# A decoder block with attention, a quantised pair of linears and 32 experts: attention of the next batch beside the back half of this one, expert weights in chunks through four slots

## The chip, the cores and the metric

One NeuronCore of a Trainium2 chip runs the whole program in one launch. The metric is the device time of an execution in microseconds (us). The core's engines are TensorE (PE), VectorE (DVE), ScalarE (ACT), GpSimd (POOL) and SyncE (SP). Each executes its own list of instructions in order, and semaphores are all that orders one engine against another. SP only issues transfers.

## The reference

The input `x` is 4 batches of 512 tokens with 512 features. In order, with all weights given:

```python
x1 = x + wo(attention(layernorm(x)))      # 16 heads, causal, one ALiBi slope per head
a  = silu(gate) * up                      # gate, up = halves of quant_linear(layernorm(x1), fside[b])
x2 = x1 + quant_linear(a, ctx_1024[b])
out = x2 + moe(layernorm(x2))             # softmax router, best 8 of 32 experts
```

`quant_linear` smooths activations against weights by the maximum of every column, scales each row to whole numbers of at most 127, rounds, multiplies, and scales back. Each expert is a gated hidden layer of width 192. Most products are made of two halves of 16 bits: a value's rounded part (hi) and what that leaves (lo); hi·hi, lo·hi and hi·lo are summed.

## The kernel before, in words

`dense_part` takes the batches one after another; `expert_part` follows behind it with new buffers and a new set of instruction streams.

For one batch, `batch(b, more)` on each engine runs these stages. **Heads**: eight pairs of heads. PE makes the scores (`scores_T`, L863/L864), ACT takes an exponential of 1280 columns for each head (`exponentials`, L502), PE multiplies by the values (`values`, L877/L882), ACT copies the result (`outputs`, L507). **Tail**: DVE inverts the sums (L754) and scales (L758), ACT and DVE split (L517, L761), PE multiplies by `wo` (L835 to L837 in `three`), DVE makes the moments of the next batch's input and normalises it (`layer_norm`, L557, L562, L566), then adds the residual (L770; the signal is `x1_ok`). **Quantised pair**: a norm, column maxima (PE transposes into banks, DVE L596), smoothing (L601 to L609), scaled rows (L622, L625), inverse scales (L631), shift, clip and round (ACT L461, DVE L638, ACT L465), transposes (PE L947, ACT L474), the weights' scales (PE L955, DVE L643, L648), the linear (PE L960, DVE L787 and L801). The twelve projections of the next batch, four each of q, k and v, are put in between as `fill` at fixed places (`PAUSES`): PE a group of twelve products (L835 to L837), ACT its rounded half (L449), DVE the rest (L579). **Route**: a second norm, transposes, logits, the best eight, their places in the table. **Maxima**: PE makes all scores of the next batch once more for the maximum of each row (`all_maxima`, L851, L853; DVE L747), and the maxima are turned into a row of the operand by a transfer (`maxima_rows`, ACT L488, L490); `route_rest` on DVE (L706 to L718) lies beside the first exponentials.

POOL splits the expert weights (`EB = 7` experts per batch). For each it waits for three loads by SP, writes hi (L406, L411) and lo (L408, L413) into the one buffer `wst`, and SP stores that (`store_and_load`); the next expert waits for the store. Behind this loop in POOL's list stand `ln_scale` for the next batch's norm (`lna`, L372), `ln_scale` for this batch's norm, `smooth`, and the 32 scatters of the batch before (`scatter_choices`, L389). At a batch's start POOL adds the bias (L399). The four experts left over (`LATE`) are loaded, split on ACT (L1229, L1230) and DVE (L1304, L1306) in `expert_part`, into slots of their own.

`expert_part`: POOL issues the last batch's 32 scatters (L1149), waits for all, gathers the lists (L1155), PE turns them, then 160 tiles of 128 rows run: gather of the rows (L1165), transposes (L1394), up products (L1416 to L1418), silu, down products (L1439), scaling (L1212), a scatter with addition (L1179). Weights of 28 experts come by a ring of four slots.

The order on POOL that the argument touches:

```python
with pool.Fori(0, EB) as n:
    ...
    nc.gpsimd.tensor_tensor(wst2[:, :, 1, :], w2f[:, :, :], wst2[:, :, 0, :], ALU.subtract).then_inc(ew_lo2.sem, 1)
if more:
    ln_scale(b + 1, 0, lna)
ln_scale(b, 0, ln)
smooth(b, 0)
scatter_choices(b, 0)
```

Of the kernel before, what the change touches and what calls it, by code (L numbers as in the profile page):

```python
# [18 lines left out]
EB = 7  # L19
LATE = E - B * EB  # L20
# [5 lines left out]
WC = KD * 2 * 2 * F  # L26
W2C = 4 * D
# [74 lines left out]
def decoder_kernel(nc, x_in, fside, ctx_w, wq, bq, wk, bk, wv, bv, wo, bo, wg, w1, v1, w2,  # L102
                   eye32_c, eye16_c, eyeb_c, mask_qk_c, mask_kq_c, k_rows_c, q_rows_c,
                   before_c, pads_c, tok_c, keep_c, base_c, rank_c, pad_pos_c, pad_pay_c, hot_c, sel_c, tile_c, out):
    with nc.sbuf_tensor("counts", [P, E], F32) as counts, nc.sbuf_tensor("pos", [P, KT], I32) as pos, \
            nc.sbuf_tensor("pay", [P, KT, 2], I32) as pay:
        split_w = nc.dram_tensor("split_w", [E, P, WC + W2C], F16, kind="Internal").ap()
        x3_rows = nc.dram_tensor("x3_rows", [TOK + P, 2 * D], F16, kind="Internal").ap()
        table = nc.dram_tensor("table", [TABLE * P, 2], I32, kind="Internal").ap()
        dense_part(nc, x_in, fside, ctx_w, wq, bq, wk, bk, wv, bv, wo, bo, wg, w1, v1, w2,  # L110
# [3 lines left out]
        expert_part(nc, w1, v1, w2, eye32_c, eye16_c, tile_c, counts, pos, pay, split_w, x3_rows, table, out)  # L114


def dense_part(nc, x_in, fside, ctx_w, wq, bq, wk, bk, wv, bv, wo, bo, wg, w1, v1, w2,
# [5 lines left out]
    with ctx:  # L123
# [14 lines left out]

# [3 lines left out]
        eps, neg_half, half = sb("eps", [P, 4], F32), sb("neg_half", [P, 4], F32), sb("half", [P, 4], F32)  # L142
        w_hi = sb("w_hi", [P, 4, KD, D], F16)
        w_lo = sb("w_lo", [P, 4, KD, D], F16)
        b_qk = sb("b_qk", [P, 2 * KD], F32)
        b_v, b_o = sb("b_v", [P, KD], F32), sb("b_o", [P, D], F32)

        x = sb("x", [P, NT, D], F32)
        x1 = sb("x1", [P, NT, D], F32)
        xn, xa = sb("xn", [P, NT, D], F32), sb("xa", [P, NT, D], F32)  # L150
        t_hi, t_lo = sb("t_hi", [P, KD, S], F16), sb("t_lo", [P, KD, S], F16)
        qk_hi, qk_lo = sb("qk_hi", [P, 8, S], F16), sb("qk_lo", [P, 8, S], F16)
        qop, kop = sb("qop", [P, H, S], F16), sb("kop", [P, H, S], F16)
        v32 = sb("v32", [P, NT, D], F32)
        mx = sb("mx", [P, NT, H], F32)
        m_row = sb("m_row", [H // 2, 2, S], F16)
        p32 = sb("p32", [P, 4, PCOLS], F32)
        rden, hot, sel = sb("rden", [P, S], F32), sb("hot", [P, HG, HD], F32), sb("sel", [P, HG, P], F32)
# [3 lines left out]
        fw = sb("fw", [P, KD, D], F32)  # L162
        cw = sb("cw", [P, KD, QI], F32)
        act = sb("act", [P, NT, QI], F32)
        th = p32[:, :, :].rearrange("p a c -> p (a c)")[:, 0:NT * QI].rearrange("p (t c) -> p t c", t=NT)
        amax, sq = sb("amax", [P, 2, KD], F32), sb("sq", [P, 6, KD], F32)
        dg = sb("dg", [P, 2, KD, P], F32)
        rowmax, rscale, rinv = sb("rowmax", [P, 2, 4], F32), sb("rscale", [P, 2, 4], F32), sb("rinv", [P, 2, 4], F32)
        half_of = lambda n: p32[:, :, :].rearrange("p a c -> p (a c)")[:, n * D * 2:(n + 1) * D * 2].bitcast(BF16).rearrange("p (t c) -> p t c", t=KD)
        xq, wqz = half_of(1), half_of(2)  # L170
        wst = sb("wst", [P, WC + W2C], F16)
        wqT, xqT = (wst[:, n * KD * D:(n + 1) * KD * D].rearrange("p (t c) -> p t c", t=KD).bitcast(BF16) for n in range(2))
        wscb = sb("wscb", [P, D], F32)
# [5 lines left out]
        x_ld, xa_ld = sig("x_ld", 1, 16), sig("xa_ld", 1, 16)
        fw_ld, cw_ld = sig("fw_ld", 1, 16), sig("cw_ld", 1, 16)  # L180

        lna = [sig(f"lna_{n}") for n in ("stats", "mean", "var", "rstd")]
        ln = [sig(f"ln_{n}", 2) for n in ("stats", "mean", "var", "rstd")]
        xa_ok, xn_ok = sig("xa_ok", 4), sig("xn_ok", 8)
        ta_mm, ta_hi_ok, ta_lo_ok = sig("ta_mm", 4), sig("ta_hi_ok", 4), sig("ta_lo_ok", 4)
        t_mm = sig("t_mm", 4)
        t_hi_ok, t_lo_ok = sig("t_hi_ok", 8), sig("t_lo_ok", 8)
        bo_dg, bo_mm, bo_ok = sig("bo_dg"), sig("bo_mm"), sig("bo_ok")
        qk_mm, qk_hi_ok, qk_lo_ok = sig("qk_mm", 8), sig("qk_hi_ok", 8), sig("qk_lo_ok", 8)
# [1313 lines left out]
```

## Time and profile before

| | us |
|---|---|
| median of 3 runs | 1653.6 |
| lowest and highest run | 1648.58 and 1667.85 |
| the profiled execution | 1648.46 |
| its span in the profile | 1646.6 |

The span is what the rows below divide up; 1.9 us of the execution lie outside it. Times in rows are from the start of the span. A row of busy time counts instructions of an engine, and an engine may be busy off the path that sets the end.

### The profile page before, as it was taken

The numbers are of one execution on the slowest core, as the hardware profiler recorded it, in microseconds if no ns is written. First come the engines' busy times: TensorE is split into PE (matmuls) and PEld (weight loads), VectorE is DVE, ScalarE is ACT, GpSimd is POOL, SyncE is SP. The second block draws the span as 40 slices with busy tenths as digits, with TensorE's granted clock in tenths as the row PEclk, the third lists the DMA queues.
The fourth block names the chain that finished last, engine by engine and source line by source line (L and its number), as shares of the span: only waits on it lengthen the run. The fifth ranks groups of instructions, "written<-read, shape, count | busy, mean of one in ns | idle before, by whom it ended". The sixth has DMA issues, their size and how long they took to land. (4 is left out here: it accounts for less than half of the span.)

```text
span 1646.6 us, 29604 instructions
## 1 busy us (share of the span) xinstructions
PE 1193.6 (72%) x8392; PEld 673.7 (41%) x8393; DVE 855.4 (52%) x2452; ACT 550.5 (33%) x1042; POOL 911.4 (55%) x670
## 2 busy tenths in 40 slices
PE   0867376596756877568532029898989999999997
PEld 0433243343333343334322015454555555555554
DVE  3253466936669266692676145444544444444453
ACT  2224044050440504405052024343433434334443
POOL 0167435774357753587344626566565666566664
PEclk9989788798887978779755559999999999999999
DMA  8455415553174621755104667878887788877776
GB/s 253 103 198 193 147 39 135 173 191 131 39 160 163 206 100 39 135 192 192 58 1 58 123 190 154 206 177 188 222 190 185 182 216 176 210 131 142 142 138 93
DMA packets 159148, 245.78 MB, mean 149 GB/s; under 512 B 22208, under 2 KB 99200, under 8 KB 159024
## 3 DMA queue, kind: packets, MB, share of 16 engines
q1 hardware_dynamic: 113616, 152.11, 31.6%
q0 software_dynamic: 41104, 84.24, 26.4%
q10 hardware_dynamic: 4352, 8.45, 1.9%
q8 instruction: 42, 0.69, 0.2%
q14 instruction: 34, 0.28, 0.1%
HBM read 142.54 MB, written 90.24 MB: 141 GB/s over the span
## 5 line engine op out<-in xcount | busy, mean ns | idle before, releaser
L1179 POOL DMA_INDIRECT out<-y,idx_s x160 | 254.2, 1588 | 207.6 <-issue 86.9
L1439 PE MATMUL ps<-wbuf,hT 128*128 (+1 forms) x800 | 217.3, 383 | 0.0
L1416 PE MATMUL ps<-wbuf,xT 128*128 x640 | 211.0, 330 | 0.2 <-issue 0.2
L1417 PE MATMUL ps<-wbuf,xT 128*128 x640 | 211.1, 330 | 0.0
L1418 PE MATMUL ps<-wbuf,xT 128*128 x640 | 210.7, 329 | 0.0
L1165 POOL DMA_INDIRECT xg<-x_rows,idx_g x160 | 157.1, 982 | 67.3 <-issue 30.2
L1331 DVE SCALAR_TENSOR_TENSOR h<-th,ps 128x192 f32<-128x192 f32 x160 | 56.5, 353 | 228.0 <-ACT th L1195 227.7
L1195 ACT ACTIVATE th<-ps 128x192 f32<-128x192 f32 x160 | 52.8, 330 | 313.0 <-PE ps L1418 313.0
L389 POOL DMA_INDIRECT table<-pay,pos x128 | 124.6, 973 | 41.7 <-issue 41.7
L406 POOL TENSOR_TENSOR wst<-fw,wscb 128x1536 f16<-128x1536 f32 x28 | 77.1, 2754 | 117.6 <-DMA split_w<-wst 77.5
L1327 DVE COPY xT<-ps 128x1024 f16<-128x1024 f16 x160 | 109.2, 682 | 12.5 <-PE ps L1394 11.9
L1439 PEld LDWEIGHTS ps<-wbuf,hT 128*128 128x128 f16 (+1 forms) x800 | 71.5, 97 | 106.4 <-issue 69.6
L1394 PE MATMUL ps<-eye16b,xg 128*128 128x128 f16 x1280 | 101.2, 223 | 16.3 <-DMA xg<-x_rows,idx_g 6.6
L1212 ACT ACTIVATE y<-ps,gcol 128x512 f32<-128x512 f32 x160 | 109.1, 682 | 2.9 <-PE ps L1439 2.9
L747 DVE TENSOR_REDUCE mx<-ps 128x1024 f32 (+3 forms) x128 | 94.9, 812 | 21.4 <-PE ps L853 21.2
L1394 PEld LDWEIGHTS ps<-eye16b,xg 128*128 128x128 f16 x1280 | 74.0, 99 | 53.9 <-issue 52.7
L851 PE MATMUL ps<-kop,qop 112*128 (+4 forms) x256 | 65.9, 339 | 31.8 <-DVE mx L747 18.0
L408 POOL TENSOR_TENSOR wst<-fw,wst 128x1536 f16<-128x1536 f32 x28 | 87.7, 3132 | 2.2
L502 ACT ACTIVATE p<-ps 128x1280 f32<-128x1280 f32 x64 | 76.3, 1236 | 37.0 <-PE ps L864 25.1
L1207 ACT COPY hT<-ps 128x384 f16<-128x384 f16 x160 | 75.8, 474 | 21.4 <-PE ps L1427 21.3
L1418 PEld LDWEIGHTS ps<-wbuf,xT 128*128 128x128 f16 x640 | 63.2, 99 | 42.5 <-issue 1.9
L1201 ACT CAST hs<-h 128x192 f16<-128x192 f32 x160 | 56.2, 351 | 71.2 <-DVE h L1334 71.2
(251 smaller groups left out, 2523.8 us busy)
## 6 DMA issues: line engine op xcount, KB each, us to landing
wbuf<-split_w SPq DMA_DIRECT2D x224, 160.0 KB
split_w<-wst SPq DMA_DIRECT2D x28, 768.0 KB, 5.7
split_w<-wst SPq DMA_DIRECT2D x28, 512.0 KB, 4.1
fw<-w SPq DMA_DIRECT2D x28, 384.0 KB, 3.5
fw<-v SPq DMA_DIRECT2D x28, 384.0 KB, 4.6
act<-w SPq DMA_DIRECT2D x28, 256.0 KB, 3.6
act<-w SPq DMA_DIRECT2D x56, 128.0 KB, 3.8
xa<-x_in SPq DMA_DIRECT2D x4, 1024.0 KB, 9.5
```

Of the source, the lines that this page charges most:

```text
L389: nc.gpsimd.indirect_dma_start(table, bass.IndirectOffsetOnAxis(ap=pos[:, c:c + 1], axis=0), pay[:, c, :], None).then_inc(tb_st.sem, 16)
L408: nc.gpsimd.tensor_tensor(wst13[:, :, 1, :], w13f[:, :, :], wst13[:, :, 0, :], ALU.subtract).then_inc(ew_lo13.sem, 1)
L747: i = nc.vector.tensor_reduce(mx[:, t, bass.ts(hp, 2)], ps[:, 2 * u:2 * u + 2, c0:c1], AX.X, ALU.max)
L1165: nc.gpsimd.indirect_dma_start(xg[:, i % AHEAD, :], None, x3_rows, bass.IndirectOffsetOnAxis(ap=idx_g[:, i % AHEAD:i % AHEAD + 1], axis=0) ...
L1179: nc.gpsimd.indirect_dma_start(out, bass.IndirectOffsetOnAxis(ap=idx_s[:, r:r + 1], axis=0), y[:, r, :], None, compute_op=ALU.add).then_in ...
L1212: nc.scalar.activation(y[:, r, :], ps[:, Y + r % 2, :], ACT.Copy, scale=gcol[:, r:r + 1]).then_inc(y_ok, 1)
L1327: nc.vector.tensor_copy(xT[:, p, :], ps16[:, XT + p, :]).then_inc(xt_ok, 1)
L1394: n = nc.tensor.transpose(ps16[:, XT + p, k * P:(k + 1) * P], xg[:, q, k * P:(k + 1) * P], eye16[:, :])
L1416: nc.tensor.matmul(o, hi, w_hi, start=(k == 0), stop=False)
L1417: nc.tensor.matmul(o, hi, w_lo, start=False, stop=False)
L1418: n = nc.tensor.matmul(o, lo, w_hi, start=False, stop=(k == KD - 1))
L1439: m = nc.tensor.matmul(ps[:, Y + p, :], l, r, start=(n == 0), stop=(n == 4))
```

## The change

`batch(b, more)` becomes `stage(b, back, more)` with `n = b + 1`: on every engine the attention of batch n (norm, projections, maxima, heads, tail) is written in turns with the back half (quantised pair, second norm, route) of batch b. `stage(-1)` has attention alone, three stages have both, the last has the back half alone. There are two sets of norm buffers and semaphores, and the back half keeps to banks 6 and 7 of the accumulator, two blocks at a time.

In the heads, scores and exponentials go in five units of 512 columns per pair over four banks. Pieces of the back half stand between pairs: on PE half of the second linear, the last transposes and the logits; on ACT the rounding of the second norm; on DVE the second linear's output, the sum x2, both norms, and the route.

```diff
-                for hp in range(1, PAIRS):
-                    exponentials(b, hp)
-                    outputs(b, hp - 1)
...
+                    exponentials(n, 1, range(UNITS))
+                    outputs(n, 0)
+                    chunks_hi(n, (19,))
+                    exponentials(n, 2, range(UNITS))
+                    outputs(n, 1)
+                    chunks_hi(n, (20,))
```

Expert weights: 8 experts per batch, so all 32 in `dense_part`. The host lays the three matrices of an expert side by side; SP loads chunks of 640 columns into four slots, ACT writes hi, POOL lo, and SP stores both halves from the slot. 32 chunks per batch, spread over each engine's list; `LATE` and what it used are gone.

```diff
+            def chunks(n, js, last):
+
+                for j in js:
+                    sp.wait_ge(c_lo.sem, c_lo.at(n, j + 1))
+                    if j + SLOTS < CHUNKS or not last:
+                        load_chunk(n, j + SLOTS)
...
+            def chunks_hi(n, js):
+
+                for j in js:
+                    q, lap = j % SLOTS, j // SLOTS
+                    act_e.wait_ge(c_ld[q].sem, c_ld[q].at(n, lap + 1))
+                    act_e.wait_ge(c_st[q].sem, c_st[q].at(n, lap))
+                    nc.scalar.copy(w16[:, q, 0, :], w32[:, q, :]).then_inc(c_hi.sem, 1)
```

DVE's end of a stage, where the next batch's norm no longer stands ahead of the residual and the route is cut into three pieces:

```diff
+                if back:
+                    final_lo(b, range(KD))
+                    route(b)
+                if more:
+                    inverse(n)
+                if back:
+                    route_gates(b)
+                if more:
+                    attention_out(n)
+                if back:
+                    route_rest(b)
+                if more:
+                    residual(n)
```

At the program's start the input is loaded first and its norm no longer stands behind the wait for the table's first fill (`init_st`); the bias product (L970 before) moves behind the projections. At the start of the experts the first eight tiles (`SOON`) get their lists by a plain load each as soon as four scatters have landed, POOL issues the gather of a tile after each further four scatters, and the gathered lists of all tiles follow; the ring of four slots now serves all 32 experts.

```diff
+            scatter_choices(0)
+            for k in range(1, TOPK):
+                scatter_choices(k)
+                gather(k - 1)
```

ACT in the first quantised linear, between two projections' rounded halves (`qk_hi<-ps`); L461 is the shift, L465 the rounding, and the semaphores waited for stand behind each row. Before:

```order
L449 ACTIVATE qk_hi<-ps,b_qk 128x512 [waits qk_mm]
L461 ACTIVATE fw<-fw,magic,rinv 128x512 [waits ri_ok]
L461 ACTIVATE fw<-fw,magic,rinv 128x512 x3
L465 ACTIVATE p32<-fw,magic 128x512 [waits q2_ok] x4
...
L449 ACTIVATE qk_hi<-ps,b_qk 128x512 [waits qk_mm]
L461 ACTIVATE xn<-xn,magic,rinv 128x512 [waits ri_ok]
```

After, the same place (L493 the rounded half of a projection, L509 the shift, L519 the rounding, L501 a chunk's hi half):

```order
L493 ACTIVATE p<-ps,b_qk 128x512
L509 ACTIVATE fw<-fw,magic,rinv 128x512 x4
L493 ACTIVATE p<-ps,b_qk 128x512
L509 ACTIVATE xn<-xn,magic,rinv 128x512 x4
L501 CAST w<-w 128x640
L519 ACTIVATE wqz<-fw,magic 128x512
```

A projection's rounded half now stands between the two shifts, where the rounding of the weights stood; that comes behind the second shift and a chunk's cast.

ACT in the middle of the heads. Before, two pairs: the exponentials of a pair's two heads (L502) and the copy of a result (L507).

```order
L502 ACTIVATE p32<-ps 128x1280 [waits pv_mm,st_mm] x2
L507 COPY o32<-ps 64x512 [waits pv_mm]
L502 ACTIVATE p32<-ps 128x1280 [waits pv_mm,st_mm] x2
L507 COPY o32<-ps 64x512 [waits pv_mm] x2
L517 CAST t_hi<-o32 128x512 [waits norm_ok] x4
```

After, two pairs (L556 the exponentials, L561 the copy, L501 a chunk):

```order
L556 ACTIVATE p32<-ps 128x512 [waits pv_mm,st_mm] x4
L556 ACTIVATE p32<-ps 128x2x256 [waits pv_mm,st_mm]
L561 COPY oT<-ps 64x512 [waits pv_mm]
L501 CAST w16<-w32 128x640 [waits c_st0,c_ld0]
L556 ACTIVATE p32<-ps 128x512 [waits pv_mm,st_mm] x4
L556 ACTIVATE p32<-ps 128x2x256 [waits pv_mm,st_mm]
```

Two exponentials have become five, and a chunk's cast, which waits for its load and for its slot's store, follows each copy.

POOL's list within a batch. Before: the bias (L399), then the loop over seven experts, which begins with L406 (its wait for the loads and the store is above it) and the norm's root (L370, L372) stands behind it.

```order
L399 TENSOR_TENSOR x<-x,b_o 128x512 [waits x_ld]
...
L406 TENSOR_TENSOR wst<-fw,wscb 128x4x384 [waits x3_st]
...
L408 TENSOR_TENSOR wst<-fw,wst 128x4x384 [waits ew_hi]
...
L411 TENSOR_TENSOR wst<-act,wscb 128x2x512 [waits ew2_st,ew2_ld]
...
L413 TENSOR_TENSOR wst<-act,wst 128x2x512 [waits ew_hi]
```

After, from the start of a stage (L386 and L388 the norm's root, L409 a chunk's lo half, L402 four scatters, L394 the smoothing's root):

```order
L386 TENSOR_TENSOR ve<-mv,eps 128x4 [waits ln_mean]
L388 TENSOR_TENSOR rstd<-ve,neg_half 128x4 [waits ln_var]
...
L409 TENSOR_TENSOR w16<-w32,w16 128x640 [waits c_hi]
...
L400 TENSOR_TENSOR idle_p<-eps 128x1 [waits r_pos]
L402 DMA table<-pay,pos 86016x2 x4
...
L394 TENSOR_TENSOR sq<-sq,half 128x4 [waits qs_rat]
```

The norm's root is first, the split of the weights is cut into pieces of one instruction that wait for ACT, and scatters and roots stand between them.

## Rows read from the trace of the kernel before

**Rows 1.** The page, busy time by engine: time, share of the span, instructions.

```profile
PE 1193.6 (72%) x8392; PEld 673.7 (41%) x8393; DVE 855.4 (52%) x2452; ACT 550.5 (33%) x1042; POOL 911.4 (55%) x670
```

**Rows 2.** Windows: busy time by stage; the stretch and its length stand first.

```profile
core 0: us, PE busy (x) PEld busy (x) DVE busy (x) ACT busy (x) POOL busy (x), PEclk, DMA share, GB/s
0.00:188.60 188.60, 107.13 (x744) 53.94 (x745) 65.07 (x96) 46.49 (x52) 77.80 (x54) 0.92 0.60 189
...
389.80:470.20 80.40, 56.78 (x300) 34.16 (x300) 54.59 (x137) 33.74 (x57) 34.17 (x37) 0.87 0.29 54
470.20:497.50 27.30, 10.09 (x98) 6.87 (x98) 20.51 (x56) 5.42 (x10) 13.48 (x9) 0.73 0.73 182
497.50:530.10 32.60, 20.47 (x145) 11.88 (x146) 29.57 (x34) 1.19 (x3) 23.85 (x10) 0.81 0.48 163
530.10:563.90 33.80, 32.70 (x376) 17.06 (x374) 5.93 (x15) 22.85 (x23) 25.61 (x11) 0.94 0.68 224
563.90:591.80 27.90, 18.71 (x56) 7.36 (x56) 15.56 (x26) 3.05 (x5) 20.07 (x10) 0.82 0.54 185
389.80:591.80 202.00, 138.74 (x974) 77.33 (x974) 126.17 (x266) 66.23 (x97) 117.18 (x74) 0.85 0.48 135
...
802.10:901.50 99.40, 35.09 (x232) 27.73 (x230) 71.74 (x196) 30.25 (x51) 39.68 (x40) 0.61 0.15 22
901.50:979.30 77.80, 4.02 (x25) 2.47 (x25) 22.34 (x66) 9.67 (x8) 38.52 (x41) 0.50 0.69 150
979.30:1460.00 480.70, 451.64 (x3196) 253.93 (x3197) 223.01 (x942) 187.95 (x455) 286.85 (x224) 0.98 0.81 189
```

**Rows 3.** Timeline of DVE, quantised pair: start, duration, tile; idle before and releaser.

```profile
403.23 0.17 DVE L601 TENSOR_SCALAR sq<-amax 128x8 f32<-128x8 f32 x1
...
422.32 0.18 DVE L631 RECIPROCAL rinv<-rscale 128x4 f32<-128x4 f32 x1
...
432.91 0.75 DVE L579 SCALAR_TENSOR_TENSOR qk_lo<-ps,b_qk,qk_hi 128x512 f16<-128x512 f32 x1 [2.89 <-ACT qk_hi L449]
...
437.72 2.41 DVE L787 SCALAR_TENSOR_TENSOR o<-ps,rscale,wscb 128x512 f32<-128x512 f32 x3 [2.92 <-PE ps L960]
...
446.75 0.17 DVE L601 TENSOR_SCALAR sq<-amax 128x4 f32<-128x4 f32 x1
```

**Rows 4.** Timeline of ACT, two pairs of heads.

```profile
541.91 0.58 ACT L507 COPY o<-ps 64x512 f32<-64x512 f32 x1 [0.65 <-PE ps L882]
542.77 2.37 ACT L502 ACTIVATE p<-ps 128x1280 f32<-128x1280 f32 x2 [0.28 <-PE ps L864]
545.88 0.58 ACT L507 COPY o<-ps 64x512 f32<-64x512 f32 x1 [0.74 <-PE ps L882]
```

**Rows 5.** Timeline of DVE, the norm's two stops in the first batch.

```profile
36.17 1.92 DVE L566 TENSOR_SCALAR xa<-xa,mv,rstd 128x512 f32<-128x512 f32 x4 [19.27 <-POOL rstd L372]
...
184.30 1.91 DVE L566 TENSOR_SCALAR xa<-xa,mv,rstd 128x512 f32<-128x512 f32 x4 [22.81 <-POOL rstd L372]
```

**Rows 6.** Timeline of PE, two projections: first and last of steps 0.216 and 0.43 apart.

```profile
411.11 0.38 PE L835 MATMUL ps<-t_hi,w_hi 128*128 128x512 f16 x1
...
413.70 0.38 PE L835 MATMUL ps<-t_hi,w_hi 128*128 128x512 f16 x1
...
427.33 0.64 PE L835 MATMUL ps<-t_hi,w_hi 128*128 128x512 f16 x1
...
431.77 0.38 PE L837 MATMUL ps<-t_hi,w_lo 128*128 128x512 f16 x1
```

**Rows 7.** Groups by line, POOL and ACT: busy us, mean ns; idle before, releaser.

```profile
L408 POOL TENSOR_TENSOR wst<-fw,wst 128x1536 f16<-128x1536 f32 x28 | 87.7, 3132 | 2.2
L1149 POOL DMA_INDIRECT table<-pay,pos x32 | 30.7, 959 | 25.0 <-POOLq L123 15.5 <-issue 9.5
...
L1229 ACT CAST wbuf<-late 128x1536 f16<-128x1536 f32 x4 | 5.9, 1472 | 67.0 <-DMA late<-w 67.0
```

**Rows 8.** Timeline of POOL, the first gather of an expert tile.

```profile
973.03 1.02 POOL L1165 DMA_INDIRECT xg<-x_rows,idx_g  x1 [17.41 <-DVE idx_g L1323]
```

More of the change, by code:

```diff
@@ L179, in dense_part @@
[L179 to L187, printed above, removed]
@@ L347, in _ @@
+            stage(-1, False)
+            with sp.Fori(0, B - 2) as b:
+                stage(b, True)
+            stage(B - 2, True, last=True)
+            for q in range(SLOTS):
+                sp.wait_ge(c_st[q].sem, c_st[q].at(B, 0))
             sp.wait_ge(out_st.sem, out_st.at(B, 0))
@@ L429, in _, with columns_hi @@
+            root_a(0)
+            stage(-1, False, True, True)
+            pool.wait_ge(init_st.sem, 48)
+            with pool.Fori(0, B - 2) as b:
+                stage(b, True, True, True)
+            stage(B - 2, True, True, False)
+            stage(B - 1, True, False, False)
         @block.scalar
         def _(act_e):
+            def columns_hi(n):
+                for k in range(KD):
+                    act_e.wait_ge(ta_mm.sem, ta_mm.at(n, k + 1))
+                    nc.scalar.copy(t_hi[:, k, :], bank[k]).then_inc(ta_hi_ok.sem, 1)
@@ L574, in fill @@
[L574 to L584 removed]
+                    dve.wait_ge(ta_hi_ok.sem, ta_hi_ok.at(n, k + 1))
@@ L655, in link, with residual, linked @@
+            def residual(n):
+                dve.wait_ge(xbo_ok.sem, xbo_ok.at(n, 4))
+                for t in range(NT):
+                    dve.wait_ge(wo_mm.sem, wo_mm.at(n, t + 1))
+                    nc.vector.tensor_tensor(x1[:, t, :], bank[t], x1[:, t, :], ALU.add).then_inc(x1_ok.sem, 1)
+            def linked(b, first):
+                step = [first]
                 def link(i):
@@ L962, in quantised @@
-                fill(NEXT(b, lin, 3, more))
-            tiles = lambda a, t: [a[:, k, t * P:(t + 1) * P] for k in range(KD)]
-            cols = lambda a: [a[:, k, :] for k in range(KD)]
-            normed_columns(0)
-            pe.wait_ge(s_wlo.sem, 5)
-            pe.wait_ge(bo_dg.sem, 1)
-            for k in range(KD):
-                i = nc.tensor.matmul(bank[0], dg[:, 0, k, :], x1[:, k, :], start=(k == 0), stop=(k == KD - 1))
-            i.then_inc(bo_mm.sem, 1)
-            fill([(0, n) for n in range(12)])
@@ L1009, in batch @@
-                quantised(b, 0, more)
-                quantised(b, 1, more)
-                pe.wait_ge(xn_ok.sem, xn_ok.at(b, 8))
-                transposes(xn, (2, 3, 4, 5), t_mm.sem)
-                pe.wait_ge(t_lo_ok.sem, t_lo_ok.at(b, 8))
-                for t in range(NT):
-                    n = three(bank[0][:, t * E:(t + 1) * E], tiles(t_hi, t), tiles(t_lo, t), cols(g_hi), cols(g_lo))
-                n.then_inc(lg_mm.sem, 1)
+                    i = three(bank[6][:, t * E:(t + 1) * E], tiles(t_hi, t), tiles(t_lo, t), cols(g_hi), cols(g_lo))
```

1547 lines of the change are left out of this document (898 added, 649 removed).

## The prediction

> **What bounds the kernel now.** I read the page's busy times first [rows 1]: PE is busy for 72% of the span, no engine is full, so the path is a chain that goes from engine to engine. The windows by stage show where [rows 2]. With the residual of each batch (x1) as the mark, x1 stands at 188.6, 389.8, 591.8 and 802.1, so a batch takes 201.2, 202.0 and 210.3 us. In the period 389.8 to 591.8 PE works 138.7, DVE 126.2, POOL 117.2 and ACT 66.2 us of 202.0: each waits for another for a third of the time or more. Only two stretches are full: the heads (PE 32.7 of 33.8) and the maxima (DVE 29.6 of 32.6, where the first exponential comes only after the last row of maxima has travelled). The norm and route stretch (470.2 to 497.5) is a chain on DVE with PE busy 10.1 of 27.3. Then the last batch's back half, 99.4 us with nothing beside it, 77.8 us before the first expert tile, and the tiles, in which PE is busy 451.6 of 480.7: these stay.
>
> So a second independent chain in the same period can gain something, but not by its whole length: two chains on in-order engines also wait for each other.
>
> **The sum.** It is made against the profiled execution (1648.46 us, span 1646.6), which lies at the lower end of the runs and 5.1 us under their median of 1653.6.
>
> *A stage with both halves.* I laid the instructions of both halves in the order in which each engine has them, with the durations of the trace, t = 0 at x1 of batch b. The marks on the quantised pair [rows 3], less 389.8:
> - smoothing of the first linear starts at 13.4 now (403.23). After: 17.8, as two projections (2.59 each [rows 6]) stand on PE ahead of the last four column maxima, and the maxima have two banks.
> - inverse scales of the activations at 32.7 (422.50). After: 39.0. DVE waits 3.7 for a projection's rounded half, which ACT now has behind the four shifts of the weights.
> - first output of the linear at 47.9 (437.72). After: 61.4. The transposes back go in place and through two banks, so that turned weights, their scales, projection 5 and the turned activations come one after the other: 50 to 61 where 4.8 lies now between the last projection's rest (432.91) and the output.
> - smoothing of the second linear at 57.0 (446.75). After: 72: projections 6, 7 and 8 are ahead of it on PE.
> - last transposes of the second linear and start of the maxima: about 80.4 now, 93.5 after; two waits for fills are gone there. That is +13.
>
> The norm, transposes, logits and route (27.3) then go beside maxima and heads, but not wholly hidden. Maxima and the first scores take about 26 where 32.6 stand now: the last row's journey is covered by the first four exponentials, which are of other heads (-6.6).
>
> Heads: 33.8 now, PE-bound, 3.97 for a pair [rows 4]. By columns 0.41 of that (3584 of 8704) are scores and masks, so 1.6, and values with sums are 2.35. After, the fifth unit of the next pair's scores needs the bank that this pair's first exponential frees, and that stands on ACT behind the copy (0.58) and a chunk's cast (1472 ns for 1536 columns, so 0.61 for 640 [rows 7]), then itself 0.5 by columns: with the signal 1.9. PE covers it with four units (1.3). The rest is idle: 0.6 to 0.8 for each of eight pairs, +6. On ACT four roundings of the second norm and four rounded transposes come in, eight casts of 0.6 on the same path (+4.8), on PE the last transposes, the logits and half of the second linear (+2.5). Together 47, +13.
>
> Tail: 27.9 now. The route (about 4) stands on DVE ahead of the inverse, the gates' piece (2.7) ahead of the scaling; the next input's moments and norm (4.8) and its wait for POOL leave. 29, +1.
>
> Sum: 93.5 + 26 + 47 + 29 = 195.5. I take 197, since DVE's larger operations meet POOL's and the bias on POOL stands behind the last chunks. Bounds: 140 from below (PE's 138.7 busy), and from above 202 + 13 + 13 + 27 = 255, nothing hidden. I take the value nearest to the chain as laid, 190 to 208 as its own width, for the three stages together ±25.
>
> *POOL and the chunks.* Now hi and lo both fall on POOL and each expert waits for its store. After, POOL does lo alone: 3132 ns for 1536 columns [rows 7] is 1.3 for 640, 32 of them 42 to 51 us a stage, and ACT's 32 casts 20 to 23, so ACT comes to about 90 of 197 and POOL to about 97. The stores and loads have four slots, some 24 us for a slot's round. I cost the ring at nothing: its cover is those 24 us against a load, cast, subtraction and store of some 15. If a chunk is late by 2 us each, 64 us a stage are not on the path, since only casts queue up; but every wait on ACT's list then holds exponentials: +10 to +20 a stage. SP takes everything in one list: its waits for operands and loads of `cw`, `x1`, `fw` stand between chunks, and a late one holds all chunks behind it.
>
> *Start.* Now DVE's first norm waits 19.27 for POOL, which waits for the table's first fill, and projections start at 51. After I get 35: -16; the bias product (5.3) goes behind the projections: +5.3. The stop of 22.81 at the residual [rows 5] goes; the last product of `wo` ends 15.5 before x1 would come, so what is late next is PE: -15.5. The heads +6.6, the maxima row -4. x1 of the first batch: 188.6 - 16 + 5.3 - 15.5 + 6.6 - 4 = 165. Bounds 155 to 185.
>
> *Last back half.* 99.4 now; two banks and in-place transposes cost again: 107. Bounds 95 to 115.
>
> *Experts.* 32 scatters by POOL at (30.7 + 9.5)/32 = 1.26 [rows 7] end at 41.2 after the start now; the first gather is issued 30.3 later (973.03 [rows 8], 901.5 + 41.2 = 942.7), its tile starts at 77.8, and tile 8, at 480.7/120 = 4.0 a tile (tile 120 starts at 1460.0), at 109.8. After, eight gathers go between (+10.1), and the lists of all tiles need the same 30.3 and the row's journey (6.3), with five scatters of results (1.6 each) ahead: 41.2 + 10.1 + 30.3 + 6.3 + 8 = 95.9. Tiles 0 to 7 run before. -13. The four late experts now come through the ring: 29.1 us not busy over 24 loads in the stretch of tiles is 1.2 for each, +5. 745.1 becomes 737. Bounds 725 to 750.
>
> Total: 165 + 3 × 197 + 107 + 737 = 1600, and 1.9 outside the span: **1602**, 2.8% under the profile's own time and 3.1% under the median. My own width: 1570 to 1637.
>
> **The rivals.**
> *One: the clock falls (slower).* The place is PE in the combined stages. A projection takes 4.82 at the granted 1.2 GHz and 2.59 at 2.4 GHz [rows 6], and the norm and route stretch, where PE has short pieces between waits, shows 0.73 [rows 2]. After, projections stand one by one between waits. About 8 of 12 on the path at 2.2 more are 18 a stage; heads with an idle gap in each pair, at the lower level throughout, are 2.7 more for each pair, 22 a stage. Heads alone at that level in all four attentions: 1602 + 88 = 1690; both: about 1745. It decides from 17 us a stage (51 over three). Against it: the quantised stretch with its fills already has such waits and shows 0.87, the heads 0.94, and the stretch from 188.6 on mixes work more densely after than before.
> The Trainium skill, "TensorE: Matmul & The Clock Gate", section "HAM oscillation — how this bites in real kernels", tells of bursts of products with waits between them, each of which begins at the slow clock again. By it the projections here would each be at the low level; the trace agrees for the one at 427.33, not for that at 411.11, which is why this is a rival and not the sum.
>
> *Two: the overlap is better than laid (faster).* PE's busy time 138.7 and DVE's 126.2 leave room; if the waits between halves fall where the other half has work, a stage is 180: 1602 - 51 = 1550. For it: many of my waits are worst cases of two orders. Against: I followed the lists and found no slack for it.
>
> *Three: the overlap gives nothing.* The 40 us of hidden work are eaten by longer heads, the chunk casts and SP's list: stages of 210 (what the third is now), start 175: 1602 + 39 + 10 = 1651, no difference. For it: the gain of 5 a stage is a small remainder of +27 and -34. Against: it needs 13 more a stage.
>
> **How the numbers follow.** Forecast 0.55 (1570 to 1637), two 0.15 (below 1570), three 0.15 (1637 to 1670), one 0.15 (above 1670). About 1% is what a measurement of this kernel can tell from no change, so faster than 1637 is 0.55 + 0.15 = 0.70, within 0.15, slower 0.15. The range that leaves out no more than two in ten: down to 1530 (0.05 below, from two) and up to 1672 (0.15 above).
>
> **What would show it.** Right: x1 marks near 165, 362, 559, 756; first exponential of a stage about 119 after x1, a pair about 4.7 with ACT's copy, cast and exponential in a row between two PE values; DVE's wait for a projection behind the shifts near 30; tile 8 about 96 after the experts' start. Wrong: PE's granted clock under 0.8 in the heads (one), a stage under 185 (two), waits of ACT for a chunk's load or store, or of SP, of more than a us (three).

## The result, and the profile after

The kernel before took 1660.7 us (median of four runs, 1648.6 to 1668.1), the changed kernel 1635.8 us (four runs, 1630.9 to 1638.4). The ratio of the fast runs is 0.9883 with a 95% interval of 0.9834 to 0.9932, where the two medians alone give 0.985. So the change is faster by 1.2%, where 1602 us and about 3% were forecast. The profiled execution after took 1638.4 us with a span of 1636.5, against 1648.5 and 1646.6 before, so the two profiles lie 10.1 us apart. Before's stands at the low end of its runs and after's is the longest of its four, so the parts below add up to 10.1 us and not to the 24.9 between the medians. Before's stages are the yardstick.

The page of the kernel after, busy time by engine (time, share of the span, instructions), against [rows 1]:

```profile
PE 1205.1 (74%) x8393; PEld 668.2 (41%) x8394; DVE 837.4 (51%) x2412; ACT 628.3 (38%) x1258; POOL 823.6 (50%) x685
```

The work has moved as the change says: POOL has lost 88 us, ACT has gained 78, and no engine is fuller than 74%. So no engine's work alone sets the end, and the path is a chain now too.

The kernel after, windows by stage, with the columns of [rows 2]. The lines are the start; the three combined stages; in the first of them the quantised pair, the maxima, the heads, and the tail from the last values to x1; the last back half; and the experts.

```profile
0.00:175.19 175.19, 111.97 (x753) 56.08 (x755) 65.95 (x96) 68.46 (x109) 53.87 (x57) 0.90 0.75 226
175.19:378.32 203.13, 137.52 (x980) 75.22 (x978) 127.20 (x259) 88.55 (x155) 95.14 (x78) 0.85 0.58 149
378.32:586.55 208.23, 139.38 (x976) 75.19 (x974) 127.52 (x259) 88.25 (x154) 94.38 (x78) 0.84 0.57 145
586.55:786.49 199.94, 135.24 (x972) 74.08 (x970) 122.72 (x246) 87.22 (x152) 93.28 (x76) 0.85 0.53 139
175.19:272.02 96.83, 60.46 (x311) 34.97 (x310) 55.91 (x136) 41.58 (x70) 33.37 (x31) 0.79 0.48 118
272.02:297.62 25.60, 17.36 (x136) 10.34 (x135) 24.89 (x35) 5.21 (x9) 21.95 (x21) 0.93 0.86 151
297.62:346.60 48.98, 40.23 (x454) 21.09 (x452) 17.09 (x40) 33.80 (x64) 22.92 (x18) 0.93 0.61 177
346.60:378.32 31.72, 19.47 (x82) 8.82 (x82) 29.31 (x50) 7.96 (x14) 16.90 (x10) 0.84 0.63 196
786.49:898.60 112.11, 37.91 (x230) 26.90 (x230) 70.91 (x189) 30.37 (x51) 40.22 (x40) 0.58 0.08 19
898.60:1636.50 737.90, 643.07 (x4489) 360.69 (x4489) 323.10 (x1363) 265.44 (x640) 446.70 (x356) 0.94 0.77 171
```

Put beside the forecast, part by part:

| part, us | before | forecast | after | after less forecast |
|---|---|---|---|---|
| start to x1 of batch 0 | 188.6 | 165 | 175.2 | +10.2 |
| three stages (mean of one) | 613.5 (204.5) | 591 (197) | 611.3 (203.8) | +20.3 |
| last back half | 99.4 | 107 | 112.1 | +5.1 |
| experts | 745.1 | 737 | 737.9 | +0.9 |
| span | 1646.6 | 1600 | 1636.5 | +36.5 |

The heart of the change, two halves side by side, brought 2.2 us over three stages. The gain is the start (-13.4) and the experts (-7.2), and the last half takes 12.7 of it back. The three stages of this one profile differ by up to 8.3 us (199.9 to 208.2). The profiles of e3, e9, e10 and e12 below, whose edits leave the combined stages as they are, have means of 202.7 to 204.4, so the mean of a stage is good to a us or so.

Inside a stage, as means of three: quantised pair 96.9 (93.5 forecast), maxima 25.6 (26), heads up to the last values 49.1 (47), tail 32.2 (29). The inverse of the sums begins 4.4 behind the last values: from the first exponential to it are 53.5, and from it to x1 27.8.

DVE's timeline after, first combined stage, then the tail, then the norm of the last back half (start, duration, tile; in brackets the idle time before and who released it), against [rows 3, 5]:

```profile
195.27 0.17 DVE L763 TENSOR_SCALAR sq<-amax 128x8 f32<-128x8 f32 x1
...
209.45 0.75 DVE L742 SCALAR_TENSOR_TENSOR p<-ps,b_qk,p 128x512 f16<-128x512 f32 x1 [3.57 <-ACT p L493]
...
215.21 0.18 DVE L789 RECIPROCAL rinv<-rscale 128x4 f32<-128x4 f32 x1
...
233.31 0.75 DVE L742 SCALAR_TENSOR_TENSOR p<-ps,b_qk,p 128x512 f16<-128x512 f32 x1 [9.19 <-ACT p L493]
...
238.78 0.75 DVE L813 SCALAR_TENSOR_TENSOR o<-ps,rscale,wscb 128x512 f32<-128x512 f32 x1 [4.12 <-PE ps L1145]
...
252.73 0.46 DVE L763 TENSOR_SCALAR sq<-amaxc 128x4 f32<-128x4 f32 x1
...
360.23 3.69 DVE L855 TENSOR_TENSOR t_lo<-oT,t_hi 128x512 f16<-128x512 f32 x4
...
874.94 1.46 DVE L727 TENSOR_SCALAR xn<-x,mv,rstd 128x512 f32<-128x512 f32 x3 [3.76 <-POOL rstd L388]
```

From x1 at 175.2 the marks are 20.1 (17.8 forecast), 40.2 at the end of the inverse scales (39.0), 63.6 (61.4), 77.5 (72): late by 1.2 to 5.5 us, and DVE waits at 209.45 and 233.31 for a projection's rounded half on ACT. The first of these waits is the forecast one (3.57 for 3.7), though it ends 34.3 after x1, where about 30 was forecast.

ACT's timeline after, one pair of heads, against [rows 4]:

```profile
312.67 0.58 ACT L561 COPY oT<-ps 64x512 f32<-64x512 f32 x1 [1.00 <-PE ps L1200]
313.27 0.72 ACT L501 CAST w<-w 128x640 f16<-128x640 f32 x1
314.02 2.56 ACT L556 ACTIVATE p<-ps 128x512 f32<-128x512 f32 x5
...
317.55 0.58 ACT L561 COPY oT<-ps 64x512 f32<-64x512 f32 x1 [0.96 <-PE ps L1200]
```

The pair takes 4.88 from copy to copy (about 4.7 forecast): copy, cast and the first exponential stand in a row between two values of PE, as laid.

PE's timeline after: the first scores of batch 0, a projection of the first combined stage, and a unit of scores in the heads. Against [rows 6]:

```profile
81.22 0.58 PE L1160 MATMUL ps<-kop,qop 112*128 112x512 f16 x1 [8.46 <-DMA kop<-p]
...
228.53 0.64 PE L1047 MATMUL ps<-t_hi,w_hi 128*128 128x512 f16 x1
228.96 0.64 PE L1048 MATMUL ps<-t_lo,w_hi 128*128 128x512 f16 x1
...
231.09 0.38 PE L1047 MATMUL ps<-t_hi,w_hi 128*128 128x512 f16 x1
...
314.68 0.28 PE L1181 MATMUL ps<-qop,kop 113*128 113x256 f16 x1 [0.74 <-ACT p L556]
```

In the start PE stands 8.46 us for an operand of the scores that SP fetches. The projection at 228.53 begins in steps of 0.43 and is at the higher level by 231.09 (0.38, as at 411.11 in [rows 6]): it begins at 1.2 GHz, behind waits of PE of 17.42 (ahead of 221.48) and 3.30 us (ahead of 226.66), and ends at 2.4. It and the one at 184.79 are the two of seven stretches of projections in this pair that begin at the lower level.

The groups by line after (busy us, mean ns of one, idle before and releasers):

```profile
L409 POOL TENSOR_TENSOR w<-w 128x640 f16<-128x640 f32 x128 | 187.1, 1476 | 364.2 <-ACT w L501 363.8
L501 ACT CAST w<-w 128x640 f16<-128x640 f32 x128 | 88.8, 724 | 39.7 <-DMA split_w<-w 35.5 <-ACT rden L538 2.5 <-issue 1.4
L1181 PE MATMUL ps<-qop,kop 113*128 113x128 f16 (+3 forms) x256 | 59.2, 309 | 40.3 <-ACT p L556 33.3 <-DVE mx L833 7.0
L855 DVE TENSOR_TENSOR t_lo<-oT,t_hi 128x512 f16<-128x512 f32 x16 | 14.8, 986 | 0.0
```

A chunk costs ACT 0.72 (0.61 forecast) and POOL 1.48 (1.3). ACT's casts wait 35.5 us for stores that free their slot, and PE's scores in the heads wait 33.3 us for the exponentials behind the casts.

### The profile page after: what moved, and what is told of

Its sections match the earlier page's. It is cut to its first block and busy times, and to the rows that moved or that the text cites. A ratio compares the mean times of both kernels' runs of the same rounds, so it can differ in the third digit from the quotient of the medians.

```text
span 1636.5 us, 29513 instructions
## 1 busy us (share of the span) xinstructions
PE 1205.1 (74%) x8393; PEld 668.2 (41%) x8394; DVE 837.4 (51%) x2412; ACT 628.3 (38%) x1258; POOL 823.6 (50%) x685
## 5 line engine op out<-in xcount | busy, mean ns | idle before, releaser
L409 POOL TENSOR_TENSOR w<-w 128x640 f16<-128x640 f32 x128 | 187.1, 1476 | 364.2 <-ACT w L501 363.8
L1737 PE MATMUL ps<-wbuf,xT 128*128 x640 | 214.7, 335 | 0.2 <-DMA wbuf<-split_w 0.2
L1738 PE MATMUL ps<-wbuf,xT 128*128 x640 | 214.1, 335 | 0.0
L1739 PE MATMUL ps<-wbuf,xT 128*128 x640 | 213.6, 334 | 0.0
L402 POOL DMA_INDIRECT table<-pay,pos x128 | 126.9, 991 | 39.0 <-issue 39.0
L833 DVE TENSOR_REDUCE mx<-ps 128x2 f32<-128x1024 f32 (+3 forms) x128 | 94.8, 816 | 32.1 <-PE ps L1161 31.8
L501 ACT CAST w<-w 128x640 f16<-128x640 f32 x128 | 88.8, 724 | 39.7 <-DMA split_w<-w 35.5
L556 ACT ACTIVATE p<-ps 128x512 f32<-128x512 f32 x160 | 82.0, 604 | 28.9 <-PE ps L1182 28.6
L1181 PE MATMUL ps<-qop,kop 113*128 113x128 f16 (+3 forms) x256 | 59.2, 309 | 40.3 <-ACT p L556 33.3
L1160 PE MATMUL ps<-kop,qop 112*128 112x512 f16 (+3 forms) x256 | 66.5, 343 | 25.0 <-DVE mx L833 16.3
```

The costliest lines, as they stand in the source:

```text
L402: nc.gpsimd.indirect_dma_start(table, bass.IndirectOffsetOnAxis(ap=pos[:, c:c + 1], axis=0), pay[:, c, :], None).then_inc(tb_st.sem, 16)
L409: nc.gpsimd.tensor_tensor(w16[:, j % SLOTS, 1, :], w32[:, j % SLOTS, :], w16[:, j % SLOTS, 0, :], ALU.subtract).then_inc(c_lo.sem, 1)
L833: i = nc.vector.tensor_reduce(mx[:, t, 2 * p:2 * p + 2], ps[:, 2 * u:2 * u + 2, c0:c1], AX.X, ALU.max)
L1737: nc.tensor.matmul(o, hi, w_hi, start=(k == 0), stop=False)
L1738: nc.tensor.matmul(o, hi, w_lo, start=False, stop=False)
L1739: n = nc.tensor.matmul(o, lo, w_hi, start=False, stop=(k == KD - 1))
```

## The experiments

Each kernel is the changed one with one edit, but for the last two. The ratio is to the kernel before in the same rounds, with its 95% interval; the kernel after has 0.9883 (0.9834 to 0.9932). Of the faster ones, the intervals of e2, e4, e5, e7 and e12 still overlap that one; what carries e2, e5 and e7 is that all their runs (1613.2 to 1624.6) lie under all four of after's, and the marks of their stages. e5 to e8 ran on another chip than the other experiments.

**Without the arithmetic of the chunks (e1).** The casts on ACT and the subtractions on POOL do 8 of 640 columns; loads, stores and waits stay, and POOL fills the slots with zeros at the program's start. So the stored expert weights are mostly zeros. (ACT and POOL, one line each.)

```diff
-nc.scalar.copy(w16[:, q, 0, :], w32[:, q, :]).then_inc(c_hi.sem, 1)
+nc.scalar.copy(w16[:, q, 0, 0:8], w32[:, q, 0:8]).then_inc(c_hi.sem, 1)
...
-nc.gpsimd.tensor_tensor(w16[:, j % SLOTS, 1, :], w32[:, j % SLOTS, :], w16[:, j % SLOTS, 0, :], ALU.subtract)
+nc.gpsimd.tensor_tensor(w16[:, j % SLOTS, 1, 0:8], w32[:, j % SLOTS, 0:8], w16[:, j % SLOTS, 0, 0:8], ALU.subtract)
```

> The changed kernel with the casts (ACT) and subtractions (POOL) of the weight chunks cut from 640 to 8 columns; loads and stores stay, so the expert weights are mostly zeros and the output is not the reference's. Theory A (the chunks' work is what eats the gain: a cast on the path of every pair, POOL's subtractions beside DVE in the tail): some 10 us less in each of three stages and 5 in the first, about 1636 - 35 = 1600. Theory B (the clock of PE and the waits between the two halves eat it): only the casts in the heads leave the path, 8 times 0.5 in each of four attentions, about 1636 - 16 = 1620 or more.

Measured: 1600.0 us, 0.9696 (0.9624 to 0.9768). The start is 164.8, the stages 194.5, 198.0 and 194.6 (mean 195.7), the last half 111.7, the experts 733.4. First exponential to the inverse of the sums falls from a mean of 53.5 to 47.3 in the combined stages, and from there to x1 from 27.8 to 25.7. Start and stages give 34.6 us back, for the arithmetic of the chunks alone, as their transfers are all still there. Of the start's 10.4, 3.9 lie before the first exponential (105.4 for 109.3; some 2 of it may be the spread of runs, as e2, which changes nothing ahead of it, has 107.3), 4.3 in the heads and 2.1 behind them. The quantised pair hardly moves. Its window in e1, and ACT's casts in e1 by line:

```profile
164.80:259.70 94.90, 59.17 (x310) 34.45 (x310) 53.32 (x136) 35.84 (x71) 21.02 (x32) 0.81 0.51 121
...
L502 ACT CAST w<-w 128x8 f16<-128x8 f32 x128 | 21.6, 197 | 38.8 <-DMA split_w<-w 34.4 <-ACT rden L539 2.5 <-issue 1.6
```

The pair still has 0.81 of the clock and 94.9 us, and the mean of the three pairs is 96.0 against 96.9. ACT's waits for the stores of a slot stay too (34.4 us, 35.5 in after), so they are not what the 36 us came from.

**The casts of ACT alone (e5).** Only the first of the two edits of e1.

> The changed kernel with ACT's casts of the weight chunks cut from 640 to 8 columns, POOL's subtractions, the loads and the stores whole (weights are then lo halves alone, and the output is not the reference's). Theory A (the casts on ACT are on the path, in the heads above all): most of the 36 us that cutting both gave, 1605 to 1612. Theory B (POOL's subtractions beside DVE are what costs): a few us, 1625 or more.

Measured: 1617.3 us, 0.9799 (0.9723 to 0.9875); start 170.8, stages 198.4, 201.7 and 198.0. That is half of e1's 36 us, so the casts and the subtractions on POOL carry about as much each, if the two add. By the marks e1 is 17.0 us under e5, and 10 of them lie between the inverse of the sums and x1: 28.1 and 25.7 us a stage, 27.5 and 24.6 in the start.

**The cast ahead of the copy (e7).** The same work, in another place of ACT's list, for six of the eight pairs.

```diff
 exponentials(n, 1, range(UNITS))
+chunks_hi(n, (19,))
 outputs(n, 0)
-chunks_hi(n, (19,))
 ...
```

> In six pairs of each attention ACT casts the chunk ahead of the copy of the result, in the time in which it waits for PE's values, not behind it. Theory A (the place of the cast, not its length, costs 0.7 in each pair): the wait of about 1.0 ahead of the copy shrinks to 0.3, 6 times 0.7 in four attentions, about 1636 - 16 = 1620. Theory B (PE or the clock sets the pair): no change.

Measured: 1614.4 us, 0.9787 (0.9711 to 0.9864), 21 us less than after. ACT's timeline in e7:

```profile
306.85 0.58 ACT L561 COPY oT<-ps 64x512 f32<-64x512 f32 x1 [0.39 <-PE ps L1200]
307.62 2.56 ACT L556 ACTIVATE p<-ps 128x512 f32<-128x512 f32 x5 [0.19 <-PE ps L1182]
310.03 0.76 ACT L501 CAST w<-w 128x640 f16<-128x640 f32 x1
311.14 0.58 ACT L561 COPY oT<-ps 64x512 f32<-64x512 f32 x1 [0.36 <-PE ps L1200]
```

The pair takes 4.29 for 4.88. The cast runs where ACT waited for PE's values anyway (1.00 before the copy at 312.67 in after, 0.36 to 0.39 here). The start is 169.8 and the stages 198.9, 198.5 and 197.5: in the mean 5.4 us for each of four attentions, though every cast is still made. The heads to the inverse take 47.9, as in e5, which has hardly any casts (47.9 to 48.8).

**Both halves on POOL (e6).** ACT makes no casts; POOL adds a column of zeros to the chunk, rounds it to 16 bits, and then subtracts.

```diff
+nc.gpsimd.tensor_tensor(w16[:, q, 0, :], w32[:, q, :], zc[:, 0:1].to_broadcast([P, CHUNK]), ALU.add).then_inc(c_hi.sem, 1)
```

> Both halves of a chunk on POOL, ACT has none. If ACT's casts are on the path and POOL is not, stages get 5 to 7 us shorter and the time is about 1610; if POOL, with 40 us more in a stage beside DVE's larger operations, becomes the bound or slows DVE, the time stays at 1636 or rises.

Measured: 1638.0 us, 0.9936 (0.9893 to 0.9979): no gain. Heads to the inverse fall to a mean of 47.3 and the start to 165.6, but the quantised pair rises to 103.5 and a stage to 208.1. The first pair's window in e6:

```profile
165.60:267.90 102.30, 60.36 (x310) 33.61 (x310) 68.01 (x137) 34.43 (x58) 57.81 (x51) 0.82 0.47 125
```

POOL works 57.81 us of it instead of 33.37, and DVE needs 68.01 instead of 55.91 for one instruction more. DVE's waits for results of POOL are 2.0 us in the pair of both kernels, so it is its own operations that grew. So the cast is paid on either engine: on ACT by what stands behind it, on POOL by DVE.

**The route earlier (e2).** The last transposes and the logits of the back half come about one pair earlier on PE, their roundings on ACT likewise. ACT's exponential of the router stands ahead of its last copies, and the casts for x3 come later. (PE's list.)

```diff
     values(n, 3)
+if back:
+    final_columns(b, (0, 1))
+if more:
     scores(n, 5, range(UNITS))
-if back:
-    final_columns(b, (0, 1))
-if more:
     values(n, 4)
+if back:
+    final_columns(b, (2, 3))
+if more:
     scores(n, 6, range(UNITS))
     values(n, 5)
 if back:
-    final_columns(b, (2, 3))
+    logits(b)
 ...
```

> The last transposes, their rounding, the logits and the router's exponential stand one to two pairs earlier in the lists of PE and ACT, so that the route on DVE starts under the last pairs; the rounding of the second norm's rows moves behind them. Theory A (the route ahead of the inverse is 4.4 us of path in each of three stages): about 13 us less than the changed kernel, 1623. Theory B (what stands earlier holds the last pairs up by as much): no change, 1632 to 1640.

Measured: 1617.2 us, 0.9813 (0.9737 to 0.9889). DVE's timeline in e2: the route's first row from the logits, the chosen experts, the inverse of the sums, and the residual, which gives x1:

```profile
331.82 0.29 DVE L884 TENSOR_REDUCE r<-ps 128x4 f32<-128x128 f32 x1 [3.84 <-PE ps L1051]
...
339.61 1.38 DVE L899 TENSOR_SCALAR chosenb<-rep 128x128 bf16<-128x128 f32 x1
340.91 3.34 DVE L847 RECIPROCAL rden<-ps 128x512 f32<-128x512 f32 x1
...
368.96 2.48 DVE L864 TENSOR_TENSOR x<-ps,x 128x512 f32<-128x512 f32 x4 [4.89 <-POOL x L420]
```

The last value ends at 339.6 and the inverse begins at 340.91, straight behind the route: 1.3 us of the route are left on the path, where after has 4.4. Heads to the inverse take 45.8 in place of 53.5, the tail behind the inverse 30.2 in place of 27.8, a stage 198.2: 5.5 us each, net. The tail gives 2.4 back because the residual now waits for POOL's bias (L420), which stands behind the last chunks in POOL's list: PE's last product of `wo` ends at 366.2, the bias at 368.9. In e8 below that wait is 4.9 to 8.1 us a stage. No run moved the bias.

**Unused products keep PE busy (e4).** Products of `w_hi`, `w_lo` into a bank that nobody reads, where PE waits: in the quantised pair behind `ri_ok` and `turned`, around the ranks, and behind the spread of the sums' inverse.

```diff
+def busy(bk_, k):
+    for r in range(k):
+        three(bank[bk_], tiles(w_hi[:, 0], 0), tiles(w_lo[:, 0], 0), cols(w_hi[:, 2]), cols(w_lo[:, 2]))
```

> PE gets groups of twelve products whose result is not used, 2 at each of the two inverse scales and 1 behind the turned weights of the first linear, 1 ahead of and 1 behind the ranks, 2 behind the selection of the tail. Theory A (the lower granted clock in the combined stages' first half, 0.79, and tail is what eats the gain): clock above 0.9 there, 4 to 7 us less a stage, about 1618. Theory B (the clock falls where PE is not on the path): the clock rises, the time does not: 1633 to 1645.

Measured: 1626.6 us, 0.9844 (0.9767 to 0.9921). Windows of e4, the first quantised pair and the tail behind the inverse:

```profile
172.70:266.40 93.70, 70.90 (x371) 38.21 (x370) 56.03 (x137) 41.08 (x69) 32.80 (x30) 0.91 0.48 119
346.40:372.60 26.20, 24.05 (x118) 11.19 (x118) 25.72 (x33) 5.91 (x10) 14.15 (x8) 1.00 0.62 192
```

The granted clock of the pair rises from 0.79 to 0.91 and the pairs take 94.5 in the mean for 96.9; the tail behind the inverse falls from a mean of 27.8 to 26.3. The median is 9 us under after's and the stages' sum 8.9 under: about half of what was expected, and the two intervals overlap.

**The start: fills, operands and slots (e3, e9, e12).** e3 moves the fills of `table`, `out` and `x3_rows` on SP behind the attention operands. e9 moves the second half of the operands ahead of chunks 5 to 7 in the first stage. e12 does that and moves the cast of chunk 9 on ACT behind the copies of v.

```diff
 attention_operands(n, 0)
+if not back:
+    attention_operands(n, 1)
 chunks(n, range(5, 8), last)
-attention_operands(n, 1)
+if back:
+    attention_operands(n, 1)
```

> In the first stage SP issues the fills of the table, of the output's spare rows and of the spare row of x3 behind the loads of the attention's operands, not ahead of them. Theory A (the fills make the first operands late, the 8.5 us that PE waits for them in the first attention): about 8 us less than the changed kernel, 1628, with the first maxima near 74 in place of 82.5. Theory B (the chunks' loads and stores in SP's list make them late): no change.

> In the first stage SP issues the loads of the k operands ahead of chunks 5 to 7, not behind them. Theory A (SP's list, in which the chunks stand between the operands, makes the first maxima late): the first maxima start 4 us earlier than the 82.5 of the changed kernel, and the time falls by as much, 1632. Theory B (the operands' own way, 24 transfers issued one after the other and landing some 8 us later, sets the start): no change.

> As the run with the k operands ahead of chunks 5 to 7, and in the first stage ACT's cast of chunk 9, which there waited 11.8 for its slot, stands behind the last two copies of v, not ahead of them. Theory A (the chunks, in SP's list and in ACT's, set the first maxima's start): it falls from 78.7 to 74 or 75, near the 71 of the forecast, and the first x1 to 170. Theory B (the operands' landing sets it whatever stands around): it stays at 78 or more.

Measured: e3 1633.2 us, 0.9896 (0.9856 to 0.9936), start 174.9. PE still stands 6.39 us for the operand, and the first maxima come at 80.0 in place of 82.5, where e2, e4, e7 and e10, which change nothing ahead of them, have 80.7 to 83.0: the fills are not the main cause. e9 1633.0 us, 0.9931 (0.9881 to 0.9982), start 173.7. The first maxima come at 78.7 in place of 82.5, about as much earlier as the six issues of chunks 5 to 7 had taken in SP's list (61.33 to 65.14 in after). But the next wait took the place of the first, as ACT's timeline in e9 shows:

```profile
75.67 0.72 ACT L504 CAST w<-w 128x640 f16<-128x640 f32 x1 [11.77 <-DMA split_w<-w]
```

ACT stands 11.77 us for a slot's store with the last two copies of v behind this cast, and PE waits 5.53 us for these. In e12 the first maxima are at 76.7 and x1 at 168.6 (170 was expected); the run takes 1628.5 us, 0.9853 (0.9780 to 0.9927). PE's timeline in e12 at the first scores:

```profile
75.91 0.38 PE L1166 MATMUL ps<-kop,qop 112*128 112x512 f16 x1 [3.01 <-DMA kop<-p]
```

Of the 8.46 for the operand, 3.01 are left. The start shows it clearly, the time less so, as its interval overlaps after's.

**The last back half (e10).** In the last stage POOL issues the scatters of parts 3 to 7 ahead of the smoothing's root.

> In the last stage, which has the back half alone, POOL issues the last 20 scatters ahead of the second linear's smoothing, in 30 us in which it waits for DVE, not behind it. Theory A (the last stage is 5 us longer than forecast because the root of the second norm stands behind the scatters): the wait of 3.8 ahead of that norm goes, the last stage takes 108 to 109 in place of 112, the time falls by 3 to 4. Theory B (the two banks and the lower clock make it longer): no change there.

Measured: 1630.3 us, 0.9916 (0.9878 to 0.9953), not to be told from after by its time. The last half is 110.4 for 112.1 (108 to 109 was expected), and DVE's wait for the norm's root falls from 3.76 to 1.40 (timeline of DVE in e10):

```profile
874.06 1.92 DVE L730 TENSOR_SCALAR xn<-x,mv,rstd 128x512 f32<-128x512 f32 x4 [1.40 <-POOL rstd L388]
```

**Together (e8, e11).** e8 is e2, e4 and e7 in one kernel; e11 adds e9 and e10.

> The earlier route, the cast ahead of the copy, and the products that keep PE busy, all three. If their gains add (-19, -16, -9 by the trace of the single runs and the theory of the swap): about 1592, below both kernels. If the earlier route's pairs already cover the cast's wait: about 1605.

> All five edits that should each take something off the changed kernel: earlier route, cast ahead of the copy, products that keep PE busy, operands ahead of chunks in the first stage, scatters ahead of the smoothing in the last. If the last two add what they should to the combination's 1595: 1587 to 1591; if the first stage and the last are bound by something else: 1595.

Measured: e8 1594.6 us, 0.9663 (0.9588 to 0.9739); e11 1594.8 us, 0.9704 (0.9594 to 0.9814). Both beat both kernels, and the two last edits add nothing that can be measured. Windows of e8, its first combined stage (quantised pair, heads to the inverse, tail behind it):

```profile
166.10:260.00 93.90, 71.79 (x371) 38.42 (x370) 56.08 (x137) 41.07 (x69) 32.81 (x30) 0.89 0.47 119
...
286.50:329.10 42.60, 39.43 (x461) 20.86 (x460) 21.01 (x58) 32.65 (x63) 18.35 (x15) 0.96 0.40 103
329.10:359.60 30.50, 25.28 (x122) 12.26 (x121) 24.86 (x33) 8.80 (x14) 19.53 (x14) 0.96 0.96 341
```

PE is busy for 39.4 of 42.6 us of the heads, 1.3 of them with unused products: this is the overlap that the change was after. Stages are 193.5, 194.6 and 190.8 (mean 193.0), 10.8 under after's. The three edits gave 18.6, 9.2 and 21.4 us alone, 49 in all, and 41 together.

## Why the prediction was wrong

The direction was right and the time lies in the range, at the upper end of my own width; the size was not: 10.1 us between the profiles, where I had 46.6. The step that failed first is the price of the chunks, which I put at nearly nothing outside the heads; a smaller part is the lower clock, for which the sum had no term. Step by step:

- *"I cost the ring at nothing."* This step failed. In the start the ring's issues stand ahead of an operand in SP's list, and the first exponential came 10.1 late (next point). In a stage the chain held the chunks only where they stand between copy and exponential, as the idle time of eight pairs (+6). A stage without their arithmetic is 8.1 us shorter (203.8 to 195.7, e1), so about 2 a stage I had not counted. The condition that I named was a chunk that comes late, at 10 to 20 a stage. Such waits came, 35.5 us in which ACT's casts wait for their slot's store, half of them in the start; but e1 keeps 34.4 of them and is 36 us faster. In the combined stages it is the length and the place of the pieces that cost, not their lateness.
- *Start 165.* By the terms of my sum the first exponential was laid at 99.2 (113.9 in before, less 16 and 4, plus 5.3) and came at 109.3. From there to x1 it took 65.9, where the sum has 65.8. Missed was the operand that stands behind chunks in SP's list (8.46 on PE). That a late transfer in SP's list holds all behind it I had written, and gave it no price in the start. With the fills out of the way 6.39 of it are left (e3). ACT's cast that waits for a slot ahead of the copies of v is the next wait, which shows as soon as the operand comes earlier (e9). In e12 the first exponential is at 103.4, 5.9 of the 10.1 back; 3.01 of the rest is the operand still.
- *Quantised pair 93.5.* 96.9 measured. Two of its seven stretches of projections begin at the lower clock, and the granted clock of the pair is 0.79. With PE kept busy it takes 94.5 (e4). So rival one was at work, with 2 to 3 us a stage here, not the 17 from which it would decide: the heads have 0.93. The Trainium skill, "TensorE: Matmul & The Clock Gate", section "HAM oscillation — how this bites in real kernels", has bursts of products between long waits each begin at the slow clock. The projection at 228.53, behind 17.42 us, agrees; the heads, where the wait shown above is 0.74 us, are no such case.
- *Heads 47.* The mechanism was right (4.88 a pair for 4.7, copy, cast and exponential in a row) and the size near (49.1). e7 confirms it from the other side: with the cast out of that row the heads are 5.6 shorter, close to the 6 that I had laid as idle time of the eight pairs.
- *Tail 29.* 32.2 measured, at 0.84 of the clock. The route's 4 ahead of the inverse were right (346.60 to 351.04 is 4.4). Behind the inverse it takes a mean of 27.8, 2.0 less without the chunks' arithmetic (e1) and 1.5 less with PE kept busy (e4). What stands last there is POOL: its bias behind the last four chunks ends at 375.80 and the residual begins at 375.83, and three of DVE's operations ahead of it take 1.89, 2.42 and 2.30 us beside these chunks (at 362.03, 363.84 and 366.30), where the same ones take 0.69, 1.22 and 1.23 without. I had named both and given them 1.5 together (195.5 to 197).
- *Last back half 107.* 112.1 measured. The norm's root behind the scatters on POOL is 2 of the 5 (e10); what the other 3 are is open.
- *Experts 737.* 737.9 measured. Tile 8 begins its products 96.1 after the start of the experts, where 96 was forecast. In before it had begun at 107.3 and not at the 109.8 that I reckoned with 4.0 a tile, so 11.2 were gained there and not 13, and behind tile 8 4.0 were lost and not 5. That the sum came out within 1 us is the luck of two small errors against each other.
- *The rivals.* Three came true in the stages so far that the overlap gave nothing: their mean is 203.8, where before has 204.5 (three itself has 210). It didn't decide the total, as the start and the experts gained beside it. Two did not come, though e8's stages of 193 show that room was there. That the gain of a stage was the small remainder of larger sums, +27 and -34, stood in the prediction as the reason for three; it should have had more than 0.15. For one, the 51 us from which I let it decide would give 1653, which my own ranges count as three.

What stays open: a stage is 8.3 us over the chain of 195.5; the chunks' 2 and the clock's 3 (e4, stages of 200.8), if they add, leave some 3 to none of the runs. And how the half of e1's gain that is POOL's divides between DVE's slower operations and what waits for POOL itself, as the residual does for the bias. No run took the one without the other.

## What to carry to other kernels

Where two chains share in-order engines, the foreign piece belongs ahead of an instruction that would wait anyway, not behind it: the same six casts cost 5.4 us an attention behind the copy and almost nothing ahead of it. A ring of transfers that is deep enough still costs its arithmetic, so every cast, subtraction and issue is priced in the list in which it stands, and what the next stage needs goes ahead of the ring's pieces: the operand in the issuing queue (e12), and, though no run here tried it, the bias on POOL. An overlap whose gain is the difference of two larger sums is forecast with a chance for no gain that fits the errors of both, and the pieces on the path (here the route and the pairs' order) are tuned after it.

## What the hardware showed that was not expected

DVE slows down beside POOL, and it depends on the operands. The groups by line of DVE in after: a subtraction with one operand in PSUM, and a product with both in SBUF.

```profile
L840 DVE TENSOR_TENSOR t_lo<-ps,t_hi 128x512 f16<-128x512 f32 x16 | 10.4, 687 | 58.5 <-ACT t_hi L567 58.5
L917 DVE TENSOR_TENSOR o<-nth,rank 128x1024 f32<-128x1024 f32 x4 | 8.5, 2116 | 0.0
```

In e1, the rows that answer to L855 (a subtraction with both operands in SBUF) and L917:

```profile
L856 DVE TENSOR_TENSOR t_lo<-oT,t_hi 128x512 f16<-128x512 f32 x16 | 10.0, 686 | 0.0
L918 DVE TENSOR_TENSOR o<-nth,rank 128x1024 f32<-128x1024 f32 x4 | 4.9, 1217 | 0.0
```

The mean of 986 ns of L855 in after is a mixture: the four of sixteen that lie wholly beside POOL's chunks take 1.89 us, the others 0.68 to 0.69, as all do in e1. L840 keeps 0.68 to 0.69 in after, though twelve of its sixteen lie beside chunks. POOL is held up too: the four chunks at 361.67 take 8.19 us, 2.05 each, where one alone takes 1.40. In e6, where POOL has 24.4 us more in the quantised pair, DVE has 12.1 more. The Trainium skill, "GPSIMD Engine Reference", section "1. Specifications", says that POOL shares its SBUF interfaces with VectorE and contends with instructions that have two SBUF inputs or run in a 2-port mode; the rows on two SBUF inputs agree. Products that nobody reads gave PE its clock back: 0.79 to 0.91 in the quantised pair, in a stretch that became 3.1 us shorter (e4).
